# Four softmax divisions moved from VectorE to ScalarE in an eight-core decoder-layer kernel

## The chip, the cores and the metric

One Trainium2 chip, all eight cores, one launch. Each core computes its own share of the output and the metric is the time of the slowest core in device microseconds (us). The engines are TensorE (PE in the rows, its weight loads PEld), VectorE (DVE), ScalarE (ACT), GpSimd (POOL) and the DMA queues (SP issues most of them).

## The reference

A post-norm decoder layer over x of shape (4, 512, 512): latent attention, cross attention to 64 context tokens, and a mixture-of-experts block, each followed by a layer norm. The change touches the first attention alone, which is, per batch:

```
q  = rms_norm(x @ wq_a) @ wq_b            # 16 heads of 128 (64 plain, 64 rotated)
c, k_pe = split(x @ wkv_a)                # 128 latents, 64 rotated key columns
k, v = split(rms_norm(c) @ wkv_b)         # per head 64 plain key columns, 128 value columns
scores = [q_nope, rope(q_pe)] @ [k_nope, rope(k_pe)].T * 128 ** -0.5
out = softmax(scores) @ v, heads side by side, @ wo
x = layernorm(x + out)
```

## The kernel before

Two cores share a batch; each takes 256 query tokens, in two tiles of 128 (t = 0 and 1), and all 512 keys. `attention_phase` goes over the 16 heads in periods: `period(n)` of each engine holds the work on head n's probabilities and on head n+1's scores. Every fp32 operand of a matmul is held as a rounded part (`_hi`, fp32r) and the rest (`_lo`); ScalarE makes the rounded part, VectorE or GpSimd subtracts it to make the rest, and TensorE runs three matmuls for each product. The order of work of each engine is written by hand; engines meet only through semaphores. No cost model or planner orders anything.

The steps of one period n, by engine (the names are those of the functions, the lines those of the profile's rows):

- TensorE: `turn(n, t)` transposes a probability tile `probs[:, t]` into the bank `TR[t]` (L458) once `probs_done` has come, and `scores(n + 1, t)` (L441) fills the score bank `S[t]`, in the rows called X; then `output(n - 2)` (L493), `values(n - 1)` (L483, which waits for `pT_lo` of tile 0 of head n because it writes into the bank TR[0]), a projection (`q_project` L409 in even periods, `k_project` L421 in odd ones) and `weigh(n)` (L472, which waits for `pT_lo` of both tiles).
- ScalarE: `keep_turned(n, t)` rounds the turned tile into `pT_hi` (L720); `softmax(n + 1, t)` (L713) takes the exponential in the bank and its sum; `keep_values` rounds `o_hi` (L734); `keep_k` rounds two halves of the keys, `k_hi` (L693, odd periods up to 11); `keep_latent` rounds `ol_hi` (L728); then the weight roundings `wqk_hi` (L709) and `wvo_hi` (L702).
- VectorE: `split_turned(n, t)` makes `pT_lo` (L954); `row_max(n + 1, t)` (L937); `normalise(n + 1, t)` takes the reciprocal of the sum (L942) and multiplies the score bank by it into `probs` (L949); `split_values` (L964), `split_k` (`k_lo`, L932), `split_latent` (`ol_lo`, L959). From period 6 on, even periods also add up the columns of a quarter of the cross-attention query weights in `stage` (L1022), and odd ones subtract the means from it (`take_means`, L1026). Both of `take_means`' tensors lie in SBUF.
- GpSimd: the rests of the weights (`wvo_lo` L1128, `wqk_lo` L1123), the rotation of q (L238, L240, L245), `q_lo` (L250), `xwq_lo` (L1164), and once, in its period 13, three steps over 1024 columns: `v_wide` (L1170), `vb_hi` (a cast, L1176) and `vb_lo` (L1178).

PAIRS is 8 and H is 16, so `keep_k` runs in odd periods 3 to 11 as part of this order, and not in 13. The name TR in a row can also be the value product, which lies in TR[0]; M is the bank of the weighed latents.

Of the kernel before, what the change touches and what calls it, by code (L numbers as in the profile page):

```python
# [8 lines left out]
ACT = mybir.ActivationFunctionType  # L9
# [9 lines left out]
QT = NQ // P  # L19
# [3 lines left out]
H, DK, ROPE, NOPE, VD = 16, 128, 64, 64, 128  # L23
# [27 lines left out]
KV_PERIOD = 1  # L51
KV_PERIODS = (KV_PERIOD + 1, KV_PERIOD + 3)
XWQ_PERIOD = 6


N_EXP, TOP, NG = 8, 6, 8
# [61 lines left out]
def attention_phase(nc, kept, dram):  # L118
# [7 lines left out]
    with ExitStack() as ctx:  # L126
# [49 lines left out]
        probs = m.sb("probs", [P, QT, T])  # L176
# [5 lines left out]
        inv = m.sb("inv", [P, 2, QT])  # L182
# [13 lines left out]
        S = kept["X"]  # L196
# [32 lines left out]
        def heads_of(ap):  # L229
            return ap.rearrange("p (h d) -> p h d", d=HD)  # L230
# [376 lines left out]
        def _(act):  # L607
# [37 lines left out]
            def keep_q(j):  # L645

                act.wait_ge(s["q_done"], j + 1)
                if j > 1:
                    act.wait_ge(s["q_swapped"], 64 * (j - 1))
                    act.wait_ge(s["q_cos_done"], j)  # L650
                act.activation(q_raw[:, :, :], q_bank(j)[:, :].rearrange("p (e q) -> p e q", e=2), ACT.Copy)\
                   .then_inc(s["q_kept"], 1)
# [21 lines left out]
            def split_q(j):  # L674

                act.wait_ge(s["q_turned"], j + 1)
                if j >= 2:
                    act.wait_ge(s["scores_done"], QT * (2 * j - 2))
                act.activation(q_hi[:, j % 2, :, :], q_rot[:, :, :], ACT.Copy).then_inc(s["q_hi_kept"], 1)  # L679
# [6 lines left out]
            def keep_k(j):  # L686

                act.wait_ge(s["k_done"], j + 1)
                if j >= 2:
                    act.wait_ge(s["scores_done"], QT * (2 * j - 2))  # L690
                for e in range(2):
                    r = e * ROPE
                    act.activation(k_hi[r:r + NOPE, j % 2, e, :], QK[r:r + NOPE, :], ACT.Copy)\  # L693
                       .then_inc(s["k_hi_kept"], 1)

            def split_vo(j, part):

                act.wait_ge(s[f"wvo_loaded{j % 2}"], 16 * (j // 2 + 1))
                if j >= 2:
                    act.wait_ge(s["y_done"], QT * (2 * j - 2))  # L700
                cols = slice(part * VO_W // 2, (part + 1) * VO_W // 2)
                act.activation(wvo_hi[:, j % 2, cols], wvo_raw[:, j % 2, cols], ACT.Copy).then_inc(s["wvo_hi_kept"], 1)  # L702

            def split_qk(j):

                act.wait_ge(s[f"wqk_loaded{j % 2}"], 16 * (j // 2 + 1))
                if j >= 2:
                    act.wait_ge(s["k_done"], j - 1)
                act.activation(wqk_hi[:, j % 2, :], wqk_raw[:, j % 2, :], ACT.Copy).then_inc(s["wqk_hi_kept"], 1)  # L709

            def softmax(n, t):
                act.wait_ge(s["max_done"], QT * n + t + 1)
                act.activation(S[t][:, :], S[t][:, :], ACT.Exp, bias=neg_max[:, n % 2, t:t + 1], scale=1.0,  # L713
                               accum_out=total[:, n % 2, t:t + 1]).then_inc(s["exp_done"], 1)

            def keep_turned(n, t):
                act.wait_ge(s["turned"], QT * n + t + 1)
                if n:
                    act.wait_ge(s["ol_done"], n)
                act.activation(pT_hi[:, :, t * P:(t + 1) * P], TR[t][:, :].rearrange("p (k q) -> p k q", k=TT),  # L720
                               ACT.Copy).then_inc(s["pT_hi_kept"], 1)

            def keep_latent(n):

                act.wait_ge(s["ol_done"], n + 1)
                if n:
                    act.wait_ge(s["o_done"], n)
                act.activation(ol_hi[:, :], latent, ACT.Copy, scale=norm_w[:, 2:3]).then_inc(s["ol_hi_kept"], 1)  # L728

            def keep_values(n):  # L730
                act.wait_ge(s["o_done"], n + 1)
                if n:
                    act.wait_ge(s["y_done"], QT * n)
                act.activation(o_hi[:, :], value, ACT.Copy).then_inc(s["o_hi_kept"], 1)  # L734

            def first_period():

                keep_turned(0, 0)
                keep_k(1)
                keep_turned(0, 1)  # L740
                act.wait_ge(s["seeded"], QT)
                split_vo(0, 0)
                softmax(1, 0)
                split_q(1)
                split_vo(0, 1)
                softmax(1, 1)
                keep_latent(0)
                split_qk(3)

            def period(n):  # L750
                j = n // 2 + 2
                keep_turned(n, 0)
                if n == H - 1:
                    keep_xwq(DT - 1)
                keep_turned(n, 1)
                if n == H - 1:
                    act.wait_ge(s["k_scaled"], 1)
                    act.activation(k_var[:, 1, :], k_var[:, 0, :], ACT.Sqrt, bias=eps_a[:, 2:3], scale=1.0 / HD)\
                       .then_inc(s["kv_parts"], 1)
                if n % 2 == 0 and j - 1 < PAIRS:  # L760
                    split_q(j - 1)
                if n + 1 < H:
                    softmax(n + 1, 0)
                if n == 1:
                    keep_q(2)
                if n in KV_PERIODS:

                    i = KV_PERIODS.index(n)
                    act.wait_ge(s["kv_done"], i + 1)
                    act.activation((k_sel, v_sel)[i][:, :], QK[:, :], ACT.Copy).then_inc(s["kv_kept"], 1)  # L770
                keep_values(n - 1)
                if n + 1 < H:
                    softmax(n + 1, 1)
                if n % 2 == 0 and 0 < j - 2:
                    split_vo(j - 2, 1)
                if n % 2 == 0 and j < PAIRS:
                    keep_q(j)
                if n > 1 and n % 2 == 1 and j < PAIRS:
                    keep_k(j)
                keep_latent(n)  # L780
                if n == 1:
                    keep_k(2)
                if n % 2 == 1 and j + 2 < PAIRS:
                    split_qk(j + 2)
                if n % 2 == 1 and j - 1 < PAIRS:
                    split_vo(j - 1, 0)
                if n == KV_PERIOD + 4:
                    act.wait_ge(s["centred"], 4)
                    act.activation(k_sq[:, :], k_sel[:, :], ACT.Square).then_inc(s["k_squared"], 1)
                c, odd = divmod(n - XWQ_PERIOD - 2, 2)  # L790
                if 0 <= c < DT - 1 and not odd:
                    keep_xwq(c)

            def keep_xwq(c):
                act.wait_ge(s["centred"], 4 + 2 * c + 2)
                act.activation(xwq_hi[:, c, :], stage[:, c, :], ACT.Copy).then_inc(s["xwq_hi_kept"], 1)
# [69 lines left out]
        def _(dve):  # L866
# [61 lines left out]
            def split_k(j):  # L928
                for e in range(2):
                    r = e * ROPE  # L930
                    dve.wait_ge(s["k_hi_kept"], 2 * j + e + 1)
                    dve.tensor_tensor(k_lo[r:r + NOPE, j % 2, e, :], QK[r:r + NOPE, :],  # L932
                                      f32(k_hi[r:r + NOPE, j % 2, e, :]), ALU.subtract).then_inc(s["k_lo_kept"], 1)
# [6 lines left out]
            def normalise(n, t):  # L940
                dve.wait_ge(s["exp_done"], QT * n + t + 1)
                dve.reciprocal(inv[:, n % 2, t:t + 1], total[:, n % 2, t:t + 1]).then_inc(s["inv_done"], 1)  # L942
                dve.wait_ge(s["inv_done"], QT * n + t + 1)
                if n:
                    dve.wait_ge(s["turned"], QT * (n - 1) + t + 1)
                elif t:

                    dve.wait_ge(s["q_turned"], 1)
                dve.tensor_scalar(probs[:, t, :], S[t][:, :], inv[:, n % 2, t:t + 1], None, ALU.mult)\  # L949
                   .then_inc(s["probs_done"], 1)  # L950
# [15 lines left out]
            def period(n):  # L966
# [25 lines left out]
                if n == 1:  # L992
                    split_k(2)
                if n == XWQ_PERIOD - 1:

# [10 lines left out]
                if n == KV_PERIOD + 5:  # L1006
                    dve.wait_ge(s["k_squared"], 1)
                    dve.tensor_reduce(k_var[:, 0, :], heads_of(k_sq[:, :]), AX.X, ALU.add).then_inc(s["k_scaled"], 1)
                c, odd = divmod(n - XWQ_PERIOD, 2)
                if 0 <= c < DT and not odd:  # L1010
# [75 lines left out]
        def _(pool):  # L1086
# [64 lines left out]
            for n in range(H):  # L1151
# [7 lines left out]
                if n % 2 == 1 and j + 2 < PAIRS:  # L1159
                    turn_q(pool, j + 2)  # L1160
                c, odd = divmod(n - XWQ_PERIOD - 2, 2)
                if 0 <= c < DT and odd:
# [1014 lines left out]
```

## Time and profile before

| | |
|---|---|
| median of 3 runs | 272.31 us (271.79 to 273.34) |
| profiled execution, its own time | 269.7 us |
| its span on the slowest core (core 6) | 267.9 us; the eight cores 264.9 to 267.9 us |
| TensorE matmul | 245.1 us busy, 91% of the span |
| TensorE weight loads | 207.2 us, 77% |
| VectorE | 195.8 us, 73% |
| ScalarE | 161.3 us, 60% |
| GpSimd | 151.7 us, 57% |

The span runs from the first to the last instruction of the core; the time adds what lies around it. Rows are of core 6. In a row of the timeline the first number is the start in us from the span's start, the second the duration in us (of the whole group where it says x2, x4), and a bracket at the end names an idle time ahead of the row and what ended it.

### The profile page before, as it was taken

What the parts mean: (1) busy time and instruction counts of PE and PEld (TensorE: products, weight loads), DVE (VectorE), ACT (ScalarE), POOL (GpSimd) and SP (SyncE); (2) the same over time, 40 slices, a digit from 0 to 9 for tenths busy, and PEclk for the clock granted to TensorE, in tenths of its full rate; (3) what the DMA queues carried; (4) which work ended last, traced back from release to release, by engine and by line L of the source; (5) the groups of instructions that cost most, each with busy time, mean ns of one, the idle gap of its engine ahead of it and who ended that gap; (6) DMA issues with size and microseconds to landing.
All of it is one profiled execution on the core that took longest, in us unless ns stands there. A gap on an engine that the chain in (4) does not pass through costs nothing. (4 is left out here: it accounts for less than half of the span.)

```text
span 267.9 us, 4361 instructions; the slowest of 8 cores (264.9 to 267.9 us)
## 1 busy us (share of the span) xinstructions
PE 245.1 (91%) x1499; PEld 207.2 (77%) x1499; DVE 195.8 (73%) x389; ACT 161.3 (60%) x317; POOL 151.7 (57%) x123
## 2 busy tenths in 40 slices
PE   7898777999998999999999979889899999999991
PEld 7796555768686787878888758666679999999991
DVE  0568766667829989898999555796656998785744
ACT  3388676765855968777877542655675733533432
POOL 3046569349439195887678556047414699853320
PEclk9999797999999999999999999999999999999997
DMA  4999441123105430211200316800058367252002
GB/s 119 298 309 266 164 99 51 52 115 104 66 5 150 170 112 7 58 63 38 83 0 1 87 72 168 313 2 0 0 180 247 91 221 235 81 157 78 5 0 78
DMA packets 15634, 29.10 MB, mean 109 GB/s; under 512 B 2582, under 2 KB 5206, under 8 KB 15612
## 3 DMA queue, kind: packets, MB, share of 16 engines
q1 hardware_dynamic: 15532, 28.69, 34.4%
q8 instruction: 12, 0.20, 0.3%
q0 software_dynamic: 80, 0.13, 0.2%
q14 instruction: 10, 0.08, 0.1%
HBM read 26.85 MB, written 0.52 MB: 102 GB/s over the span
## 5 line engine op out<-in xcount | busy, mean ns | idle before, releaser
L1627 POOL TENSOR_TENSOR gu_lo<-gu_raw,gu_hi 128x512 fp32r<-128x512 f32 (+1 forms) x24 | 31.3, 1330 | 5.8 <-ACT gu_hi L1616 5.8
L1128 POOL TENSOR_TENSOR wvo_lo<-wvo_raw,wvo_hi 128x1280 fp32r<-128x1280 f32 x8 | 23.6, 2946 | 18.0 <-ACT wvo_hi L702 18.0
L713 ACT ACTIVATE X<-X,neg_max 128x512 f32<-128x512 f32 x32 | 21.1, 660 | 12.6 <-DVE neg_max L937 11.6
L1749 PE MATMUL GU<-xT_hi,gu_hi 128*128 128x256 f32 x112 | 28.2, 284 | 0.0
L1749 PE MATMUL GU<-xT_hi,gu_lo 128*128 128x256 f32 x112 | 28.0, 282 | 0.0
L954 DVE TENSOR_TENSOR pT_lo<-TR,pT_hi 128x512 fp32r<-128x512 f32 x32 | 21.9, 685 | 5.5 <-ACT pT_hi L720 5.2
L949 DVE TENSOR_SCALAR probs<-X,inv 128x512 f32<-128x512 f32 x32 | 24.0, 751 | 1.1
L937 DVE TENSOR_REDUCE neg_max<-X 128x1 f32<-128x512 f32 x32 | 21.8, 681 | 2.0 <-PE X L441 2.0
L458 PE MATMUL TR<-ident,probs 128*128 128x128 f32 x128 | 19.9, 279 | 2.4 <-DVE probs L949 1.2
L1749 PEld LDWEIGHTS GU<-xT_hi,gu_hi 128*128 128x128 f32 x112 | 21.4, 191 | 0.7 <-ACT xT_hi L93 0.4
L1749 PEld LDWEIGHTS GU<-xT_hi,gu_lo 128*128 128x128 f32 x112 | 21.4, 191 | 0.3
L2017 POOL TENSOR_TENSOR fh_lo<-h,fh_hi 128x256 fp32r<-128x256 f32 x12 | 9.8, 816 | 20.3 <-DVE fh_hi L1901 20.3
L720 ACT ACTIVATE pT_hi<-TR 128x512 fp32r<-128x512 f32 x32 | 18.5, 595 | 4.1 <-PE TR L458 3.8
L472 PE MATMUL M<-pT_hi,c_hi 128*128 128x256 f32 x64 | 18.9, 295 | 1.8 <-DVE pT_lo L954 1.8
L1844 ACT ACTIVATE silu<-GU,bias 128x256 f32<-128x256 f32 x16 | 7.5, 473 | 21.5 <-PE GU L1749 21.5
L1123 POOL TENSOR_TENSOR wqk_lo<-wqk_raw,wqk_hi 128x640 fp32r<-128x640 f32 x8 | 12.5, 1565 | 13.2 <-ACT wqk_hi L709 13.2
L458 PEld LDWEIGHTS TR<-ident,probs 128*128 128x128 f32 x128 | 15.5, 143 | 5.7 <-issue 1.9
L441 PE MATMUL X<-k_hi,q_hi 128*128 128x512 f32 x32 | 16.0, 501 | 2.6 <-DVE q_lo L897 1.7
L472 PE MATMUL M<-pT_hi,c_lo 128*128 128x256 f32 x64 | 18.1, 282 | 0.0
L472 PE MATMUL M<-pT_lo,c_hi 128*128 128x256 f32 x64 | 18.1, 282 | 0.0
L1749 PE MATMUL GU<-xT_lo,gu_hi 128*128 128x256 f32 x112 | 18.0, 283 | 0.0
L250 POOL TENSOR_TENSOR q_lo<-q_rot,q_hi 128x512 fp32r<-128x512 f32 x7 | 9.2, 1318 | 11.9 <-ACT q_hi L679 11.8
(388 smaller groups left out, 787.9 us busy)
## 6 DMA issues: line engine op xcount, KB each, us to landing
gu_raw<-in_wgu_dram SPq DMA_DIRECT2D x6, 1024.0 KB, 6.3
wvo_raw<-in_wvo_dram SPq DMA_DIRECT2D x8, 640.0 KB, 4.2
dn_raw<-in_wdn_dram SPq DMA_DIRECT2D x6, 512.0 KB, 6.2
wqk_raw<-in_wqk_dram SPq DMA_DIRECT2D x8, 320.0 KB, 7.1
stage<-in_xwkv_dram SPq DMA_DIRECT2D x1, 1024.0 KB, 10.3
stage<-in_xwq_dram SPq DMA_DIRECT2D x1, 1024.0 KB, 8.0
stage<-in_xwo_dram SPq DMA_DIRECT2D x1, 1024.0 KB, 5.1
gu_raw<-in_wsu_dram SPq DMA_DIRECT2D x2, 512.0 KB, 3.7
```

What stands on the lines that cost most here:

```text
L441: mm = pe.matmul(S[t][:, :], lhsT, rhs, start=i == 0, stop=i == 2)
L458: mm = pe.transpose(TR[t][:, k * P:(k + 1) * P], probs[:, t, k * P:(k + 1) * P], ident[:, :])
L472: mm = pe.matmul(latent, lhsT, rhs, start=k == 0 and i == 0, stop=k == TT - 1 and i == 2)
L713: act.activation(S[t][:, :], S[t][:, :], ACT.Exp, bias=neg_max[:, n % 2, t:t + 1], scale=1.0, accum_out=total[:, n % 2, t:t + 1]).then_inc ...
L720: act.activation(pT_hi[:, :, t * P:(t + 1) * P], TR[t][:, :].rearrange("p (k q) -> p k q", k=TT), ACT.Copy).then_inc(s["pT_hi_kept"], 1)
L937: dve.tensor_reduce(neg_max[:, n % 2, t:t + 1], S[t][:, :], AX.X, ALU.max, negate=True)\
L949: dve.tensor_scalar(probs[:, t, :], S[t][:, :], inv[:, n % 2, t:t + 1], None, ALU.mult)\
L954: dve.tensor_tensor(pT_lo[:, :, t * P:(t + 1) * P], TR[t][:, :].rearrange("p (k q) -> p k q", k=TT), f32(pT_hi[:, :, t * P:(t + 1) * P]), ...
L1123: pool.tensor_tensor(wqk_lo[:, j % 2, :], wqk_raw[:, j % 2, :], f32(wqk_hi[:, j % 2, :]), ALU.subtract)\
L1128: pool.tensor_tensor(wvo_lo[:, j % 2, :], wvo_raw[:, j % 2, :], f32(wvo_hi[:, j % 2, :]), ALU.subtract)\
L1627: op = pool.tensor_tensor(gu_lo[:, k % 2, d, 0:width(k)], gu_raw[:, k % 2, d, 0:width(k)], f32(gu_hi[:, k % 2, d, 0:width(k)]), ALU.subtract)
L1749: mm = pe.matmul(GU[k % 2 * HT + a][:, u * NQ:(u + 1) * NQ], lhsT, rhs, start=i == 0, stop=i == len(steps) - 1)
```

## The change

`BY_ACT` is `range(8, 15, 2)`, that is heads 8, 10, 12 and 14. For tile 1 of these heads VectorE still takes the reciprocal of the sums, and no longer multiplies. ScalarE does it: an ACTIVATE with Copy and the reciprocal as a per-partition scale, from the score bank to `probs`. In ScalarE's order it stands in the odd periods 7, 9, 11 and 13 behind `keep_k` (where there is one) and ahead of `keep_latent`. It waits for the reciprocal (`inv_done`) and for the transposes of the tile's former contents (`turned`), and raises `probs_done` in VectorE's place.

```
+BY_ACT = tuple(range(XWQ_PERIOD + 2, H - 1, 2))
...
+            def normalise_last(n):
+                t = QT - 1
+                act.wait_ge(s["inv_done"], QT * n + t + 1)
+                act.wait_ge(s["turned"], QT * (n - 1) + t + 1)
+                act.activation(probs[:, t, :], S[t][:, :], ACT.Copy, scale=inv[:, n % 2, t:t + 1]).then_inc(s["probs_done"], 1)
...
                 if n > 1 and n % 2 == 1 and j < PAIRS:
                     keep_k(j)
+                if n + 1 in BY_ACT:
+                    normalise_last(n + 1)
                 keep_latent(n)
...
             def normalise(n, t):
                 dve.wait_ge(s["exp_done"], QT * n + t + 1)
                 dve.reciprocal(inv[:, n % 2, t:t + 1], total[:, n % 2, t:t + 1]).then_inc(s["inv_done"], 1)
+                if t == QT - 1 and n in BY_ACT:
+                    return
                 dve.wait_ge(s["inv_done"], QT * n + t + 1)
```

## Rows read from the trace of the kernel before

**Rows 1.** Busy time by stretch, heads 7 to 15 (seven of the eight stretches left out)
```profile
101.10:108.80 7.70, 7.64 (x47) 6.24 (x46) 7.43 (x14) 6.72 (x14) 3.41 (x4) 1.00 0.00 0
...
sum 53.00, PE 51.98 PEld 44.65 DVE 49.66 ACT 41.08 POOL 41.01; mean PE 6.50 PEld 5.58 DVE 6.21 ACT 5.14 POOL 5.13
```
**Rows 2.** Groups by line and shape, 95 to 148 us
```profile
L949 DVE TENSOR_SCALAR probs<-X,inv 128x512 f32<-128x512 f32 x16 | 12.0, 751 | 0.6
...
L720 ACT ACTIVATE pT_hi<-TR 128x512 fp32r<-128x512 f32 x17 | 9.8, 594 | 1.1 <-PE TR L458 0.8
...
L728 ACT ACTIVATE ol_hi<-M,norm_w 128x256 fp32r<-128x256 f32 x9 | 4.3, 473 | 1.8 <-PE M L472 1.7
...
L734 ACT ACTIVATE o_hi<-TR 128x256 fp32r<-128x256 f32 x8 | 3.0, 379 | 1.5 <-PE TR L483 1.5
```
**Rows 3.** Timelines of ScalarE, VectorE, TensorE, periods 7 and 8
```profile
101.68 0.47 ACT L728 ACTIVATE ol_hi<-M,norm_w 128x256 fp32r<-128x256 f32 x1
102.06 0.73 ACT L709 ACTIVATE wqk_hi<-wqk_raw 128x640 fp32r<-128x640 f32 x1
...
103.31 1.07 ACT L720 ACTIVATE pT_hi<-TR 128x512 fp32r<-128x512 f32 x2
...
103.54 0.69 DVE L1026 SCALAR_TENSOR_TENSOR stage<-mean,stage 128x512 f32<-128x512 f32 x1
104.14 0.69 DVE L954 TENSOR_TENSOR pT_lo<-TR,pT_hi 128x512 fp32r<-128x512 f32 x1
...
102.25 0.60 PE L458 MATMUL TR<-ident,probs 128*128 128x128 f32 x4
...
104.98 0.36 PE L483 MATMUL TR<-ol_hi,wvo_hi 128*128 128x256 f32 x1
```
**Rows 4.** Timelines of ScalarE, VectorE, GpSimd, TensorE, periods 9 and 10
```profile
115.16 0.47 ACT L728 ACTIVATE ol_hi<-M,norm_w 128x256 fp32r<-128x256 f32 x1
...
116.79 1.52 DVE L1026 SCALAR_TENSOR_TENSOR stage<-mean,stage 128x512 f32<-128x512 f32 x1
118.24 0.68 DVE L954 TENSOR_TENSOR pT_lo<-TR,pT_hi 128x512 fp32r<-128x512 f32 x1
...
116.46 1.30 POOL L1164 TENSOR_TENSOR xwq_lo<-stage,xwq_hi 128x512 fp32r<-128x512 f32 x1
...
116.05 0.60 PE L458 MATMUL TR<-ident,probs 128*128 128x128 f32 x4
...
119.06 0.36 PE L483 MATMUL TR<-ol_hi,wvo_hi 128*128 128x256 f32 x1 [0.33 <-DVE pT_lo L954]
```
**Rows 5.** Timelines of ScalarE and VectorE, periods 11 and 12
```profile
130.24 1.12 ACT L720 ACTIVATE pT_hi<-TR 128x512 fp32r<-128x512 f32 x2
...
131.47 0.69 DVE L954 TENSOR_TENSOR pT_lo<-TR,pT_hi 128x512 fp32r<-128x512 f32 x1
```
**Rows 6.** Timelines of ScalarE, VectorE, GpSimd, periods 13 and 14
```profile
140.94 0.47 ACT L728 ACTIVATE ol_hi<-M,norm_w 128x256 fp32r<-128x256 f32 x1 [0.39 <-PE M L472]
...
145.21 0.66 ACT L713 ACTIVATE X<-X,neg_max 128x512 f32<-128x512 f32 x1
...
140.58 0.17 DVE L942 RECIPROCAL inv<-total 128x1 f32<-128x1 f32 x1
...
141.85 0.74 DVE L1026 SCALAR_TENSOR_TENSOR stage<-mean,stage 128x512 f32<-128x512 f32 x1
142.56 0.69 DVE L954 TENSOR_TENSOR pT_lo<-TR,pT_hi 128x512 fp32r<-128x512 f32 x1
...
144.37 0.68 DVE L937 TENSOR_REDUCE neg_max<-X 128x1 f32<-128x512 f32 x1
...
139.64 2.40 POOL L1170 TENSOR_TENSOR v_wide<-v_sel,vmask 128x1024 f32<-128x1024 f32 x1
142.11 1.38 POOL L1176 CAST vb_hi<-v_wide 128x1024 fp32r<-128x1024 f32 x1
```
**Rows 7.** TensorE's timeline, period 15
```profile
149.67 0.39 PE L483 MATMUL TR<-ol_hi,wvo_hi 128*128 128x256 f32 x1 [0.50 <-POOL wvo_lo L1128]
```

## The prediction

> **What bounds the kernel now.** I read the busy time by stretch first, for the heads that the edit touches. From 95 to 148 us TensorE is busy 51.98 of 53.00 us, so all its gaps there come to 1.02 us; VectorE is busy for 49.66 us and ScalarE for 41.08 us [rows 1]. The reader is to see two things. First, TensorE sets the pace almost wall to wall, and the edit gives it no less work: what it can win in this stretch is at most those 1.02 us, 0.38% of the profiled 269.7 us. Second, in a stretch of head 8 (101.1 to 108.8 us) VectorE is at 7.43 and ScalarE at 6.72 of 7.70 us [rows 1]: ScalarE's spare time is not much larger than VectorE's, and the average hides where in the period it lies. So I then read the timelines of ScalarE, VectorE, GpSimd and TensorE period by period [rows 3 to 6] and moved the starts, and last the timeline behind the stretch, for what carries a delay on [rows 7].
>
> **The price of the moved step.** VectorE loses four instructions of 0.751 us [rows 2], 3.0 us in all. ScalarE gets four. None of that form is in the trace. Nearest rows: a Copy of 128x512 from a PSUM bank takes 0.594 us; at 128x256, one with a per-partition scale takes 0.473 and one without 0.379, so the scale pointer costs 0.094 us [rows 2]. I take 0.594 + 0.094 = 0.69 us. The bounds are 0.594 (no pointer cost) and 0.751 (VectorE's own). Instructions of ScalarE overlap their neighbour: `ol_hi` starts at 101.68, would end at 102.15, and the next starts at 102.06 [rows 3]. So each division pushes what is queued behind it by 0.60 us (0.50 to 0.66). The Trainium skill, "ScalarE: Activation LUTs", What ACT_TABLE_LOAD costs, gives 186 ns + 0.833 ns an element and about 93 ns for each pointer operand, with 93 ns of overlap; an estimate from that page is 0.71 us and a push of 0.61, and the trace agrees with the pointer's 93 ns (94 here).
>
> Queued behind it, in this order: `ol_hi` (VectorE's `ol_lo` waits), `wvo_hi` (GpSimd waits), and above all the next period's `pT_hi`, from which VectorE makes `pT_lo` and for which TensorE's `values` and `weigh` wait. Now period by period, in the times of the old trace. A handover between engines costs about 0.04 us to VectorE and 0.15 us to TensorE (`pT_lo` ends at 104.14 + 0.69 = 104.83, TensorE starts at 104.98 [rows 3]).
>
> **Period 7 (head 8), +0.39 us.** ScalarE is without a gap here: `ol_hi` started at 101.68 behind the keys, so the division runs 101.68 to 102.37. TensorE turned that tile at 102.25 [rows 3]; it will now start at about 102.50. `pT_hi` of head 8 moves from 103.31 to 103.91 and ends at 104.50; VectorE, which started `pT_lo` at 104.14 [rows 3], starts at 104.54, ends at 105.23, and TensorE's `values` comes at 105.37 in place of 104.98: +0.39 us, the late turn included. VectorE's saved 0.75 us buys nothing, since it now waits for ScalarE. With a push of 0.50 it is +0.29, with 0.66 +0.45. From here all engines run 0.39 later together, and their relative times stay.
>
> **Period 9 (head 10), 0.** Here TensorE idles 0.33 us for `pT_lo`, which started at 118.24 [rows 4]. That looks like room for the relief. But the step ahead of it, `take_means`, took 1.52 us where the same step took 0.69 [rows 3, 4]: GpSimd was in `xwq_lo` until 116.46 + 1.30 = 117.76, and `take_means` ended at 118.31, 0.55 later [rows 4]. It was waiting for GpSimd, not working. After the edit `ol_hi` moves from 115.16 to 115.76 and ends at 116.23, `ol_lo` starts at 116.27 and `take_means` arrives 0.40 later, at 116.67: still behind GpSimd's start at 116.46, and it ends at 118.31 as before. ScalarE's `pT_hi` would be there by 117.4. Gain 0, loss 0. The turn of the tile, at 116.05 [rows 4], finds its probabilities at 115.16 + 0.69 = 115.85 and the handover of 0.15.
>
> **Period 11 (head 12), 0.** `pT_hi` moves from 130.24 to 130.84 and ends at 131.43; with the handover VectorE starts at 131.47, which is exactly where it started before [rows 5]. The relief and the push cancel; a push of 0.66 would cost 0.06.
>
> **Period 13 (head 14), +0.84 us.** No key roundings here. The reciprocal ends at 140.58 + 0.17 = 140.75 and the division starts at 140.78; `ol_hi` moves from 140.94 to 141.38 and ends at 141.85 [rows 6], `ol_lo` starts at 141.89, and `take_means` arrives at 142.29 in place of 141.85. Before, it was let in at the end of GpSimd's `v_wide` (139.64 + 2.40 = 142.04) and ended 0.55 later, at 142.59 [rows 6]. Now it comes when GpSimd has begun its cast at 142.11. The cast's row is 1.38 us long, but it overlaps `take_means` from 142.11 to 142.59; if the two exclude each other, 0.48 us of the row is waiting and the cast itself takes 0.90, ending at 143.01. `take_means` then ends at 143.56, and `pT_lo` of head 14 starts at 143.53 in place of 142.56 [rows 6], +0.97. VectorE has no gap from there to the end of period 14. The last `row_max` ends at 144.37 + 0.68 + 0.97 = 146.02, so the exponential that started at 145.21 [rows 6] starts at 146.05, +0.84; behind it stand `wvo_hi`, GpSimd's `wvo_lo`, and `values` at 149.67, which waited for just that [rows 7]. So +0.84 us reaches the path.
>
> If the cast does not exclude `take_means`, only ScalarE's push counts: `pT_hi` would start at 142.39 in place of 141.94, VectorE at 143.02, +0.46, and the exponential +0.34. The trace shows the exclusion for GpSimd's two-input steps [rows 4, 6] and not for a cast. The Trainium skill, "SBUF — State Buffer", SBUF: two separate sides, says that a VectorE step with two SBUF inputs and a GpSimd step that reads SBUF take one shared pair of ports, and that whoever starts first holds it to its end. By that rule the cast excludes it; the case below with +0.34 is what the sum gives without the rule. I take the exclusion because in every overlap shown one of the two rows is longer than its like or ends 0.55 behind the other.
>
> **Sum.** 0.39 + 0 + 0 + 0.84 = 1.23 us on 269.7, +0.46%. I take it that nothing behind the stretch gives the delay back or makes it grow: `values` of period 15 already waits for the delayed chain [rows 7], and what follows it works on its result. On the median, which is 2.6 us above the profiled execution: 272.31 + 1.23 = 273.5 us.
>
> **Rivals.** A measurement of this kernel can tell about 0.5%, 1.36 us, from no change.
> (a) The forecast, 273.5 us. Chance 0.44.
> (b) The cast and `take_means` run side by side: 0.39 + 0.34 = 0.73 us, 273.0 us. For it: no row of a cast shows waiting beyond doubt. Chance 0.18.
> (c) The other side: slower beyond 0.5%, because ScalarE's queue becomes the bound in every edited period. Place: `pT_hi` behind the division. Price: 4 x 0.60 = 2.4 us, 274.7 us. It decides if the divisions push by 0.9 us, not 0.60, or if the handover adds that much: period 11 has no slack at all and period 9 about 0.9 us. For it: period 7 and 11 have ScalarE without a gap; against it: `take_means` sets period 9's end whatever ScalarE does. A half of it (period 7 and 13 at their upper prices, 0.45 + 1.32 with a cast of the full 1.38 us, 1.8 us in all) is past 0.5% already. Chance 0.24.
> (d) VectorE was the bound and its relief reaches TensorE: in period 9 `take_means` would have to arrive 0.21 us earlier than worked out, ahead of `xwq_lo` at 116.46. It then ends near 117.1, and TensorE's 0.33 us go; with all gaps of the stretch gone it is 1.02 us, 271.3 us. For it: VectorE is busy 94% of the stretch. Against: ScalarE's `pT_hi` is then late instead. Chance 0.14.
>
> **Range and chances.** Leaving a tenth on either side of (d) and (c), 272.0 to 274.8 us. The likeliest cases' own range, (a) and (b), is 0.6 to 1.8 us, 272.9 to 274.1. Faster by over 0.5% needs more than all gaps of TensorE: 0.05. Slower by over 0.5%: nearly all of (c) and about a third of (a), 0.38. Within 0.5%: 0.57.
>
> **What would show it.** In the changed trace: four ACT Copy rows `probs<-X,inv` of 0.69 us; a gap on TensorE ahead of the second turn in period 7 of about 0.25 us; VectorE idle ahead of `pT_lo` of head 8, released by `pT_hi`; `take_means` of period 9 still near 1.5 us or longer; in period 13 `take_means` of 1.2 us or more, ending 0.55 behind the cast, and the cast 0.90 us long (by (b): 0.69 and 1.38). TensorE's `values` of period 8 would come 0.39 later, that of period 15 1.23 later. The prediction is wrong if ScalarE's rows behind the division don't move by 0.60, if `take_means` slips in front of `xwq_lo`, or if something behind 150 us gives the delay back.

## The result, and the profile after

The changed kernel took 273.41 us (median of 15 runs) against 272.31 us of the kernel before (median of 15), 1.10 us more. Some executions of either kernel are slower because the cores of one die lag, and the ratio leaves these out: it is 1.0048, with a 95% interval of 1.0031 to 1.0065, or +1.3 us (0.8 to 1.8). The forecast was 273.5 us and +1.23. Measured once more, beside the kernel before at 269.9 us, the ratio was 1.0050 (1.0027 to 1.0072).

The profiled execution is not the place to read this from by its total: it took 275.26 us, with a span of 273.4 us on core 4, 5.5 us more than the span before. The row of the granted clock shows why.

From the page of the changed kernel, TensorE's granted clock in 40 slices of the span:

```profile
PEclk9999797999999999999999999999999888989999
```

And the changed kernel's busy time by stretch, behind the attention (PE, PEld, DVE, ACT, POOL, then the granted clock):

```profile
210.00:230.00 20.00, 20.00 (x130) 18.94 (x129) 17.49 (x28) 10.40 (x13) 15.67 (x13) 0.82 0.50 167
230.00:250.00 20.00, 20.00 (x136) 18.93 (x136) 13.54 (x20) 6.77 (x8) 10.87 (x12) 0.89 0.42 132
```

The kernel before had 1.00 in the same stretches. From TensorE's `values` in period 15 to the end of the span it is 121.3 us here (273.4 - 152.09) and 118.2 before (267.9 - 149.67 [rows 7]), in code that the change doesn't touch. So the comparison is made where the clock is 1.00 in both: from TensorE's `values` of period 7 to its `values` of period 15, called the stretch below. Before, it is 51.02 to 51.10 us on the eight cores (median 51.06); after, 52.27 to 52.36 (median 52.30): +1.24 us. Period by period (median of the cores, from one `values` to the next):

| `values` of period | 8 | 9 | 10 | 11 | 12 | 13 | 14 | 15 |
|---|---|---|---|---|---|---|---|---|
| before | 6.36 | 7.46 | 6.62 | 7.45 | 6.11 | 6.33 | 5.43 | 5.30 |
| after | 6.72 | 7.47 | 6.60 | 7.47 | 6.12 | 6.30 | 5.47 | 6.15 |

Two intervals changed, by 0.36 and 0.85 us. The lines of these places follow, from core 4 of the changed kernel. They stand 1.16 us later than those of [rows 3] and, behind period 8, 1.52 us later than those of [rows 4 to 6].

Timelines of ScalarE, VectorE and TensorE, periods 7 and 8, against [rows 3]:

```profile
102.83 0.69 ACT L721 ACTIVATE probs<-X,inv 128x512 f32<-128x512 f32 x1
103.42 0.47 ACT L735 ACTIVATE ol_hi<-M,norm_w 128x256 fp32r<-128x256 f32 x1
...
105.03 1.08 ACT L727 ACTIVATE pT_hi<-TR 128x512 fp32r<-128x512 f32 x2
...
103.92 0.48 DVE L970 SCALAR_TENSOR_TENSOR ol_lo<-M,norm_w,ol_hi 128x256 fp32r<-128x256 f32 x1 [0.28 <-ACT ol_hi L735]
...
105.66 0.69 DVE L965 TENSOR_TENSOR pT_lo<-TR,pT_hi 128x512 fp32r<-128x512 f32 x1 [0.65 <-ACT pT_hi L727]
...
103.58 0.66 PE L459 MATMUL TR<-ident,probs 128*128 128x128 f32 x4
...
106.50 0.36 PE L484 MATMUL TR<-ol_hi,wvo_hi 128*128 128x256 f32 x1 [0.18 <-DVE pT_lo L965]
```

The reader is to see the two brackets on VectorE. It has got rid of 0.75 us of work and idles 0.28 + 0.65 us instead, both times for ScalarE. `pT_hi` stands at 105.03 - 1.16 = 103.87, 0.56 later than before [rows 3].

VectorE, GpSimd and TensorE, periods 9 and 10, against [rows 4]:

```profile
117.78 0.48 DVE L970 SCALAR_TENSOR_TENSOR ol_lo<-M,norm_w,ol_hi 128x256 fp32r<-128x256 f32 x1 [0.29 <-ACT ol_hi L735]
118.19 1.64 DVE L1037 SCALAR_TENSOR_TENSOR stage<-mean,stage 128x512 f32<-128x512 f32 x1
...
117.98 1.29 POOL L1175 TENSOR_TENSOR xwq_lo<-stage,xwq_hi 128x512 fp32r<-128x512 f32 x1
...
120.57 0.36 PE L484 MATMUL TR<-ol_hi,wvo_hi 128*128 128x256 f32 x1 [0.32 <-DVE pT_lo L965]
```

`take_means` still comes behind GpSimd's start and ends 0.56 us behind its end (119.83 against 119.27). It began 0.12 us earlier in the period and ended where it did before.

ScalarE and VectorE, periods 11 and 12, against [rows 5]:

```profile
132.34 1.08 ACT L727 ACTIVATE pT_hi<-TR 128x512 fp32r<-128x512 f32 x2
...
132.97 0.69 DVE L965 TENSOR_TENSOR pT_lo<-TR,pT_hi 128x512 fp32r<-128x512 f32 x1
```

`pT_hi` came 0.58 us later (130.82 in the old time) and `pT_lo` where it did before (131.45 against 131.47).

Timelines of ScalarE, VectorE, GpSimd and TensorE, periods 13 to 15, against [rows 6, 7]:

```profile
142.30 0.69 ACT L721 ACTIVATE probs<-X,inv 128x512 f32<-128x512 f32 x1 [0.23 <-DVE inv L951]
...
147.62 0.66 ACT L714 ACTIVATE X<-X,neg_max 128x512 f32<-128x512 f32 x1
...
143.39 0.48 DVE L970 SCALAR_TENSOR_TENSOR ol_lo<-M,norm_w,ol_hi 128x256 fp32r<-128x256 f32 x1 [1.12 <-ACT ol_hi L735]
143.79 1.40 DVE L1037 SCALAR_TENSOR_TENSOR stage<-mean,stage 128x512 f32<-128x512 f32 x1
145.11 0.68 DVE L965 TENSOR_TENSOR pT_lo<-TR,pT_hi 128x512 fp32r<-128x512 f32 x1
...
143.60 1.04 POOL L1187 CAST vb_hi<-v_wide 128x1024 fp32r<-128x1024 f32 x1
144.72 2.74 POOL L1189 TENSOR_TENSOR vb_lo<-v_wide,vb_hi 128x1024 fp32r<-128x1024 f32 x1
...
152.09 0.39 PE L484 MATMUL TR<-ol_hi,wvo_hi 128*128 128x256 f32 x1 [0.36 <-POOL wvo_lo L1139]
```

The cast now runs first and ends at 144.64; `take_means` ends at 145.19, 0.55 later. Then the places are changed: `vb_lo`, 2.42 us long in the kernel before, is 2.74 us long here, having waited for `take_means` in its turn (it ends 2.27 us behind it).

### The profile page after: what moved, and what is told of

It is laid out like the page before. It is cut to its first block and busy times, and to the rows that moved or that the text cites. A ratio compares the mean times of both kernels' runs of the same rounds, so it can differ in the third digit from the quotient of the medians.

```text
span 273.4 us, 4361 instructions; the slowest of 8 cores (267.5 to 273.4 us)
## 1 busy us (share of the span) xinstructions
PE 250.1 (91%) x1499; PEld 211.2 (77%) x1499; DVE 193.6 (71%) x385; ACT 163.4 (60%) x321; POOL 150.9 (55%) x123
## 5 line engine op out<-in xcount | busy, mean ns | idle before, releaser
L1760 PE MATMUL GU<-xT_hi,gu_hi 128*128 128x256 f32 x112 | 29.6, 295 | 0.0
L1760 PE MATMUL GU<-xT_hi,gu_lo 128*128 128x256 f32 x112 | 29.4, 293 | 0.0
L1760 PEld LDWEIGHTS GU<-xT_hi,gu_hi 128*128 128x128 f32 x112 | 23.0, 205 | 0.7 <-ACT xT_hi L94 0.4
L1760 PEld LDWEIGHTS GU<-xT_hi,gu_lo 128*128 128x128 f32 x112 | 23.0, 205 | 0.3
L960 DVE TENSOR_SCALAR probs<-X,inv 128x512 f32<-128x512 f32 x28 | 21.0, 751 | 1.0
L1760 PE MATMUL GU<-xT_lo,gu_hi 128*128 128x256 f32 x112 | 18.8, 292 | 0.0
```

The costliest lines, as they stand in the source:

```text
L1760: mm = pe.matmul(GU[k % 2 * HT + a][:, u * NQ:(u + 1) * NQ], lhsT, rhs, start=i == 0, stop=i == len(steps) - 1)
```

## The experiments

Ten runs, of nine further kernels and the changed one again, were made on three chips, each beside the kernel before on the same chip. A stretch is the median of the eight cores in one profiled execution. It agrees within 0.1 us over the cores, and the changed kernel's within 0.03 us over its two profiled executions, so it tells apart what the ratios, with intervals of some 0.4%, can't. Rows shown are of the slowest core of each.

**Head 8 alone.**

```
-BY_ACT = tuple(range(XWQ_PERIOD + 2, H - 1, 2))
+BY_ACT = (8,)
```

> ScalarE divides tile 1 of head 8 alone. Measure: the time on one core from TensorE's `values` in period 7 to its `values` in period 15, which is 51.06 us in the kernel before (98.61 to 149.67 us on core 6) and 52.33 in the changed one (99.76 to 152.09 on core 4). Theory (each head's price is worked out from its own queue): 51.06 + 0.37 = 51.4 us, all of it between the `values` of periods 7 and 8 (6.37 us before, 6.74 here); ratio 1.001. Rival (each division costs the same share of the 1.27 us, through ScalarE's load): 51.06 + 0.32 = 51.4 here too, so this run tells the two apart only together with the next two.

Measured: stretch 51.43 us, +0.37; the interval to `values` of period 8 is 6.71; ratio 1.0016 (0.9996 to 1.0037).

**Heads 10 and 12 alone** (`BY_ACT = (10, 12)`).

> ScalarE divides tile 1 of heads 10 and 12 alone. Theory: no change, 51.1 us between the `values` of periods 7 and 15: take_means of period 9 still waits for GpSimd (1.5 to 1.7 us long), and in period 11 the relief and the push cancel. Rival (each division costs its share of ScalarE's time): +0.63 us, 51.7. Rival (VectorE was the bound in period 9 and its relief reaches TensorE): 50.7, with the 0.33 us gap of TensorE ahead of `values` of period 10 gone. Ratio by the theory 1.000.

Measured: stretch 51.04 us, -0.02; ratio 1.0005 (0.9989 to 1.0021). Two divisions cost nothing and gain nothing. With this the equal share of ScalarE's load falls, and so does VectorE as the bound of period 9 in this order of work.

**Head 14 alone** (`BY_ACT = (14,)`).

> ScalarE divides tile 1 of head 14 alone. Theory: +0.88 us, 51.9 us between the `values` of periods 7 and 15, all of it between those of periods 14 and 15 (5.29 us before, 6.15 here); take_means of period 13 takes 1.4 us because it comes after GpSimd's cast has begun and ends 0.55 us behind the cast. Rival (equal shares): +0.32, 51.4. Ratio by the theory 1.003.

Measured: stretch 51.97 us, +0.91, of which 0.86 lie ahead of `values` of period 15 (6.16 against 5.30); ratio 1.0032 (1.0014 to 1.0050). The other 0.05 us are spread over earlier intervals, as the 0.04 ahead of `values` of period 14 in the table above. The three prices, 0.37 - 0.02 + 0.91 = 1.26 us, make up the whole (1.24 and 1.27 in the two measurements).

**The cast in halves**, in the changed kernel.

```
-                    pool.tensor_copy(vb_hi[:, :, :, :], v_wide[:, :, :, :]).then_inc(kept["spread"], 1)
+                    pool.tensor_copy(vb_hi[:, 0:2, :, :], v_wide[:, 0:2, :, :])
+                    pool.tensor_copy(vb_hi[:, 2:4, :, :], v_wide[:, 2:4, :, :]).then_inc(kept["spread"], 1)
```

> The changed kernel with GpSimd's cast of 128x1024 made in two casts of 128x512. Theory (the cast holds VectorE's take_means off for as long as one instruction lasts): take_means of period 13 is let in between the halves, some 0.5 us earlier, is about 0.9 us long in place of 1.40, and the time between the `values` of periods 7 and 15 falls from 52.33 to about 51.85 us. It stands against the floor that ScalarE's pT_hi sets: at least +0.37 and +0.34 us over the kernel before, 51.77. Rival (take_means is slow in period 13 for another reason than the cast, for example v_wide's results or bandwidth): no change, 52.3 us.

Measured: stretch 51.88 us, 0.42 less than the changed kernel; ratio 1.0037 (1.0022 to 1.0052). VectorE's and GpSimd's timelines of that kernel, period 13:

```profile
142.98 0.97 DVE L1037 SCALAR_TENSOR_TENSOR stage<-mean,stage 128x512 f32<-128x512 f32 x1
...
142.80 0.61 POOL L1187 CAST vb_hi<-v_wide 128x512 fp32r<-128x512 f32 x1
143.36 1.07 POOL L1188 CAST vb_hi<-v_wide 128x512 fp32r<-128x512 f32 x1
```

`take_means` gets in at the end of the first half (143.41), ends 0.54 behind it at 143.95, and the second half, which is the same work as the first, shows 1.07 us: it waited for `take_means`. No semaphore can have done this, as only the second half raises one. A one-input step of GpSimd thus excludes `take_means` as a two-input step does, in both directions. Rival (b) is refuted.

**The changed kernel again.**

> The changed kernel as it is, once more, beside the kernel before on the same chip, to learn whether the lower granted clock of its profiled execution (0.962 on the slowest core, 0.981 before) belongs to the change. Theory: it does not; the clock differs from execution to execution, the time between the `values` of periods 7 and 15 is 52.3 us again, and the ratio is 1.003 to 1.007. Rival: the change itself lowers the clock behind the attention stage; then the kernel before, run beside it, shows 0.99 and this one 0.97 on most cores, and the ratio would hold more than the 1.27 us (0.47%) of the stretch.

Measured: stretch 52.33 us; ratio 1.0050 (1.0027 to 1.0072), and a clock of 0.985 to 0.999 on its cores. The low clock of the first profiled execution was not the change's: two other kernels, with stretches of 51.05 and 51.34 us, showed 0.8 in the same slices, both on a chip on which the kernel before took 272.5 us, while it took 269.5 and 269.9 on the other two. The kernel before itself had a mean clock of 0.976 on that chip, as those two had beside it, and of 0.99 on the other two. What sets a chip apart in this is open.

**Head 8 with a weight rounding out of the way.**

```
-BY_ACT = tuple(range(XWQ_PERIOD + 2, H - 1, 2))
+BY_ACT = (8,)
...
                 if n % 2 == 0 and j - 1 < PAIRS:
                     split_q(j - 1)
+                if n == 8:
+                    split_qk(7)
...
-                if n % 2 == 1 and j + 2 < PAIRS:
+                if n % 2 == 1 and j + 2 < PAIRS and n != 7:
                     split_qk(j + 2)
```

> Head 8 alone on ScalarE, and ScalarE's rounding of the query and key weights (wqk_hi, 0.73 us), which stands between the division and pT_hi in period 7, moved behind pT_hi and q_hi of period 8. Theory (the price of head 8 is the later pT_hi): pT_hi is back at its old place, VectorE no longer idles ahead of pT_lo of head 8, and what remains is the late turn of the tile on TensorE, +0.23 us in place of +0.37: 51.3 us between the `values` of periods 7 and 15. Rival (the late turn is the whole price, pT_hi's shift being hidden): the same +0.37, 51.4.

Measured: stretch 50.80 us, 0.26 less than the kernel before and 0.5 less than expected; ratio 0.9978 (0.9957 to 0.9998). Head 8 has no price left: 6.38 us to `values` of period 8. The gain is in period 10, 6.39 in place of 6.62, and 0.05 us of it in period 9. TensorE's timeline, periods 7 and 8:

```profile
102.95 0.66 PE L459 MATMUL TR<-ident,probs 128*128 128x128 f32 x4
...
105.29 0.39 PE L494 MATMUL Y<-wvo_hi,o_lo 128*128 128x512 f32 x1
105.52 0.28 PE L484 MATMUL TR<-ol_hi,wvo_hi 128*128 128x256 f32 x1
```

The turn of tile 1 is late as in the changed kernel, and it costs nothing. In the kernel before, the last `output` in front started at 104.53 and such rows follow each other by 0.23 us, so `values` could have come at 104.76 and came at 104.98 [rows 3]; the late turn falls into that hole of 0.22 us.

**That rounding moved, without any division.**

> No division on ScalarE at all; only the rounding wqk_hi of period 7 stands behind q_hi of period 8, as in the run with head 8 that came out at 50.80 us between the `values` of periods 7 and 15, 0.26 under the kernel before. Theory (that gain is VectorE's relief: with head 8's division gone from VectorE, and pT_hi not pushed, VectorE and with it GpSimd's chain run 0.27 us earlier in period 8, and take_means of period 9 is let in earlier): without the division VectorE is without a gap again and nothing changes, 51.06 us. Rival (the gain is the moved rounding's own): 50.8 us here too.

Measured: stretch 51.05 us; ratio 0.9999 (0.9974 to 1.0025). So the 0.26 us were VectorE's relief: a division moved to ScalarE does help, once it doesn't push `pT_hi`. The timelines of the run before this one show the way that it takes, through GpSimd: counted as in [rows 4], `wvo_lo` of period 8 starts at 107.86 in place of 108.14, `xwq_lo` of period 9 at 116.17 in place of 116.46, and `take_means` behind it ends at 118.02 in place of 118.31, though it arrives 0.17 us later than before.

**`take_means` ahead of `ol_lo`**, in the changed kernel (periods 7, 9, 11, 13).

```
+                c, odd = divmod(n - XWQ_PERIOD, 2)
+                if 0 <= c < DT and odd:
+                    take_means(heads_of(stage[:, c, :]), mean[:, 0:XH], s["centred"], 4 + 2 * c)
                 split_latent(n)
...
-                if 0 <= c < DT and odd:
-                    take_means(heads_of(stage[:, c, :]), mean[:, 0:XH], s["centred"], 4 + 2 * c)
```

> The changed kernel with take_means of the odd periods 7 to 13 ahead of VectorE's wait for ol_hi, in the idle time that the moved division leaves. Theory (take_means behind GpSimd is what sets the end of period 9 and adds to the price in period 13, and VectorE has idle time ahead of ol_lo): period 9 loses TensorE's gap of 0.32 us, period 13's pT_lo starts when ScalarE's pT_hi is ready, 0.6 us earlier; 52.33 - 0.32 - 0.6 = 51.4 us between the `values` of periods 7 and 15, ratio 1.001. Rival (ScalarE's queue alone is the price): 52.3 us.

Measured: stretch 51.15 us, 1.15 less than the changed kernel, where 0.92 was expected, and 0.09 above the kernel before; ratio 0.9985 (0.9968 to 1.0003). To `values` of period 10 it is 6.11 us, to that of period 15 5.60: 0.30 us of head 14's price stay. That is ScalarE's push, as `pT_lo` of head 14 now starts at 143.37, 0.05 us behind the end of the first `pT_hi` (142.73 + 0.59). The gains are 0.49 us in period 10, 0.55 in period 15 and 0.07 in period 11, the last not expected.

**The same in period 9 alone, in the kernel before.**

> The kernel before, with nothing on ScalarE, and take_means of period 9 alone ahead of ol_lo, so that it arrives before GpSimd's xwq_lo has begun. Theory: take_means takes 0.7 us in place of 1.52, TensorE's gap of 0.33 us ahead of `values` of period 10 goes, and the time between the `values` of periods 7 and 15 is 50.7 us; ratio 0.999. Rival (take_means is slow there for another reason): no change, 51.06 us.

Measured: stretch 50.48 us, 0.58 less, more than the 0.33 expected; ratio 0.9976 (0.9953 to 0.9999). The interval to `values` of period 10 is 6.12, 0.50 less, and that of period 11 is 0.07 less. Its timelines of VectorE and GpSimd:

```profile
117.23 0.69 DVE L1028 SCALAR_TENSOR_TENSOR stage<-mean,stage 128x512 f32<-128x512 f32 x1
...
117.31 1.78 POOL L1166 TENSOR_TENSOR xwq_lo<-stage,xwq_hi 128x512 fp32r<-128x512 f32 x1
```

`take_means` is first by 0.08 us, and now it is GpSimd that waits. This kernel, which moves nothing to ScalarE, has the shortest stretch of all that ran; by the ratios it can't be told from the two with 0.9978 and 0.9985.

**Both gains together**: head 8, the moved rounding, and `take_means` of period 9 first.

> Head 8 alone on ScalarE, wqk_hi of period 7 behind q_hi of period 8, and take_means of period 9 ahead of ol_lo. Theory (both edits win the same gap of TensorE, the one ahead of `values` of period 10, which can be won once): 50.5 us, as with take_means moved alone (50.48). Rival (the gains add up): 50.2 us.

Measured: stretch 51.34 us, 0.3 more than the kernel before, where 50.5 was expected; ratio 1.0019 (0.9997 to 1.0040). Neither theory holds. The two timelines:

```profile
114.61 0.75 DVE L962 TENSOR_SCALAR probs<-X,inv 128x512 f32<-128x512 f32 x1 [0.28 <-DVE inv L953]
...
116.70 1.47 DVE L1041 SCALAR_TENSOR_TENSOR stage<-mean,stage 128x512 f32<-128x512 f32 x1
118.20 0.48 DVE L972 SCALAR_TENSOR_TENSOR ol_lo<-M,norm_w,ol_hi 128x256 fp32r<-128x256 f32 x1
...
116.33 1.29 POOL L1179 TENSOR_TENSOR xwq_lo<-stage,xwq_hi 128x512 fp32r<-128x512 f32 x1
```

`xwq_lo` now starts 0.37 us ahead of `take_means`, which waits for it, with `ol_lo` and `pT_lo` queued behind: 6.92 us to `values` of period 10 in place of 6.12. Counted from the start of the stretch, `xwq_lo` starts 0.26 us earlier than in the run before, as the relief of head 8 had brought GpSimd forward, and `take_means` arrives 0.19 us later. The first line shows why: VectorE idles 0.28 us behind a reciprocal of head 10. It does so in all three kernels in which head 8 alone is on ScalarE and in none of the others; what it waits for there is open. Without the 0.19 us `take_means` would still have come second.

## Why the prediction was right, and where it was not

- **Price of the division on ScalarE.** 0.69 us forecast, 0.69 measured on all four, with a push of 0.59 (103.42 - 102.83). The estimate from the Trainium skill, "ScalarE: Activation LUTs", What ACT_TABLE_LOAD costs, was 0.71, 0.02 more than the row.
- **Period 7, +0.39.** 0.36 measured, 0.37 alone. The mechanism, `pT_hi` pushed and VectorE idle for it, is shown by the brackets and by its removal. One step of it was over-rated: the late turn, put at 0.25 us, was 0.18 (102.24 to 103.58, 1.34 us between the two turns in place of 1.16) and is wholly hidden by the hole ahead of `values`. The sum took only the later `pT_lo`, so it held. That the relief buys nothing is true only while `pT_hi` is pushed: with the weight rounding out of its way it bought 0.26 us.
- **Period 9, 0, and period 11, 0.** -0.02 us for both. `take_means` stayed behind `xwq_lo`, and in period 11 `pT_lo` started within 0.02 us of where it had.
- **Period 13, +0.84.** 0.85 ahead of `values` of period 15, and 0.91 for head 14 alone. Of it 0.30 are ScalarE's push (0.34 forecast as case (b)), and the rest is the wait for the cast. The cast itself takes 1.04 us, not the 0.90 worked out from its row; its end was forecast at 143.01 and is 144.64 - 1.52 = 143.12. The sign given for it, a cast of 0.90 us, did not come. The working took away the whole wait and with it the start of the cast: a step that has waited ends sooner behind its release than its free row is long, by some 0.14 us (1.04 - 0.90 here; 0.61 - 0.48 for the half cast, which ends at 144.43). The Trainium skill, "SBUF — State Buffer", SBUF: two separate sides, says that the pair of ports is held for a whole instruction; the trace agrees, as `take_means` ends 0.54 to 0.56 us behind the end of GpSimd's step in every place shown where it waited for one.
- **Sum, +1.23.** 1.24 measured. That the two agree to 0.01 us is in part luck: head 8 was 0.02 to 0.03 too high and head 14, at 0.91 alone, 0.07 too low.
- **What the edit could win.** The bound of 1.02 us was read wrongly. The idle time of 0.33 us ahead of 119.06 [rows 4] is counted from the end of the matmul in front. TensorE's timeline of the kernel before has these two in front of it:

```profile
118.11 0.39 PE L493 MATMUL Y<-wvo_lo,o_hi 128*128 128x512 f32 x1
118.34 0.40 PE L493 MATMUL Y<-wvo_hi,o_lo 128*128 128x512 f32 x1
```

They follow each other by 0.23 us and are 0.39 long. The next could have started at 118.57, so the hole was 0.49 us, and closing it won 0.50. So the gaps of TensorE in the stretch were more than 1.02 us, and the bound on a gain was no bound, though no kernel here won more than 0.58 us.

- **Rival (c)**, a price for each division, is refuted by heads 10 and 12; **rival (d)**, VectorE as the bound, was wrong for this edit, though `take_means` ahead of `xwq_lo`, its own condition, did win what it said and more in another kernel.
- **Behind the stretch** nothing gave the delay back: where the mean clock of a core is at least 0.996, it is 118.0 to 118.1 us from `values` of period 15 to the end of the span, in the kernel before (cores 0 and 2) as in the changed kernel run again (cores 0 and 6). The ratios, 1.3 us with some 0.5 on either side, agree with the 1.24 and 1.27 of the stretch.

## What to carry to other kernels

Before work is moved from the busier engine to the one with spare time, look at what stands behind it in the new engine's queue: here four equal moves cost 0.37 us, nothing for the two in the middle, and 0.91 us, by the slack of what stood behind each. Where a step of VectorE and one of GpSimd exclude each other, as `take_means` and the steps of GpSimd do here, an instruction that comes 0.1 to 0.4 us later can lose its place to one that lasts 1 us or more, so small shifts don't add up and have to be worked out in order of arrival. And idle time counted from the end of a matmul's row is less than the time that can be won.

## What was not expected of the hardware

GpSimd's cast, with one input, holds off a VectorE step with two SBUF inputs and is held off by it: the same 128x512 cast took 0.61 us and, behind `take_means`, 1.07. The forecast had taken this as the likelier case, from overlaps alone. New to it was the start-up: VectorE's step takes 0.55 us from the moment that it is let in, 0.14 less than its row of 0.69 when nothing is in the way, and the half cast 0.48 in place of 0.61.
